# Two transformer layers on one core: stages of their own with barriers, or one ordered program with boundary steps among attention units

**Profiler page.** The page is one execution under the profiler, slowest core; times in us unless marked ns, Lnnn a source line. Parts: engine busy times, 40 slices in busy tenths (PEclk is TensorE's granted clock), DMA queues, the critical chain, the costliest instruction groups (busy, mean ns, idle before and its releaser), DMA issues. The chain is left out here.

```text
span 1628.9 us, 32306 instructions
## 1 busy us (share of the span) xinstructions
PE 1392.8 (86%) x13008; PEld 577.2 (35%) x13008; DVE 1290.4 (79%) x1850; ACT 1063.1 (65%) x1196; POOL 281.5 (17%) x554
## 2 busy tenths in 40 slices
PE   3469999999999577888658999999999999999757
PEld 2223434344433233455512333333333323332445
DVE  3778888888885268877669999999999999994362
ACT  2617777777778255644216888888888888889322
POOL 1522313132322212222100000000000000000341
PEclk9759999999999689989857999999999999999888
DMA  3521111110100000002210000000000000000000
GB/s 108 137 91 30 30 36 34 31 43 23 43 4 3 1 0 1 0 1 87 89 39 21 22 22 22 22 22 22 22 22 22 22 22 22 2 3 3 1 26 26
DMA packets 42256, 47.86 MB, mean 29 GB/s; under 512 B 11264, under 2 KB 26496, under 8 KB 41984
## 3 DMA queue, kind: packets, MB, share of 16 engines
q1 hardware_dynamic: 41680, 45.32, 9.3%
q10 hardware_dynamic: 432, 0.53, 0.1%
HBM read 30.22 MB, written 15.47 MB: 28 GB/s over the span
## 5 line engine op out<-in xcount | busy, mean ns | idle before, releaser
L339 DVE TENSOR_REDUCE l_negp<-l_ps 128x2 f32<-128x1024 f32 (+2 forms) x832 | 952.2, 1181 | 74.0 <-PE l_ps L395 35.6
L309 ACT ACTIVATE l_pT<-l_ps 128x1024 f32<-128x1024 f32 (+1 forms) x832 | 819.8, 992 | 200.4 <-PE l_ps L411 171.3
L432 PE MATMUL l_ps<-l_pT,l_vs 128*32 128x256 f32 (+3 forms) x6640 | 512.2, 384 | 2.1 <-POOL l_pT L276 1.5
L389 PE MATMUL l_ps<-Ks,Qs 48*128 48x512 bf16 (+3 forms) x1792 | 334.8, 374 | 55.9 <-DVE l_negp L339 24.0
L411 PE MATMUL l_ps<-Qs,Ks 51*128 51x512 bf16 (+3 forms) x1792 | 319.4, 365 | 15.5 <-DVE l_negp L339 8.8
L432 PEld LDWEIGHTS l_ps<-l_pT,l_vs 128*32 128x32 f32 x6640 | 134.2, 108 | 167.7 <-issue 138.1
L411 PEld LDWEIGHTS l_ps<-Qs,Ks 51*128 51x128 bf16 x1792 | 81.0, 93 | 316.1 <-issue 148.5
L389 PEld LDWEIGHTS l_ps<-Ks,Qs 48*128 48x128 bf16 x1792 | 88.3, 94 | 215.7 <-ACT l_pT L309 91.4
L276 POOL TENSOR_SCALAR_AFFINE_SELECT l_pT<-l_pT 128x512 f32<-128x512 f32 x128 | 81.1, 635 | 302.5 <-ACT l_pT L309 302.4
L263 POOL CAST l_parts<-l_negm 128x16 bf16<-128x16 f32 x64 | 12.6, 196 | 430.6 <-DVE l_negm L344 427.4
L749 PE MATMUL m_ps<-m_three,wx 128*128 128x512 f32 x112 | 61.7, 687 | 16.8 <-DVE m_three L911 16.4
(11 more groups left out here) (130 smaller groups left out, 1166.5 us busy)
## 6 DMA issues: line engine op xcount, KB each, us to landing
Qs<-scr_q SPq DMA_DIRECT2D x128, 64.0 KB
Ks<-scr_k SPq DMA_DIRECT2D x64, 96.0 KB
Qs<-scr_q SPq DMA_DIRECT2D x128, 32.0 KB
Ks<-scr_k SPq DMA_DIRECT2D x64, 64.0 KB
scr_q<-a_part SPq DMA_DIRECT2D x8, 384.0 KB, 3.7
scr_k<-a_part SPq DMA_DIRECT2D x8, 384.0 KB, 3.9
scr_q<-m_three SPq DMA_DIRECT2D x4, 768.0 KB, 3.5
scr_k<-m_three SPq DMA_DIRECT2D x4, 768.0 KB, 4.3
```

The source lines that it names most:

```text
L309: act.activation(dst, src, ACT.Exp, scale=SCALE).then_inc(exped, 1)
L339: dve.tensor_reduce(dst, src, AX_X, ALU.max, negate=True).then_inc(reduced, 1)
L389: last = pe.matmul(outs[par], Qs[s][r:r + MROW, h2, qt * P:(qt + 1) * P], Ks[s][r:r + MROW, h2, at:at + w], start=True, stop=True)
L432: last = pe.matmul(pv_ps[q % 2][32 * h:32 * h + 32, a:a + wide], vs[g % 2][:, kt, h, :], pT[m % PRING][:, h, a:a + wide], start=n == first ...
```

**Old kernel.**

| | before |
|---|---|
| median of 3 runs | 1631.87 us (1630.77 to 1632.95) |
| profiled execution, its own time | 1630.6 us |
| span of the profile | 1628.9 us |
| TensorE busy | 1392.8 us (86%) |
| VectorE busy | 1290.4 us (79%) |
| ScalarE busy | 1063.1 us (65%) |
| GpSimd busy | 281.5 us (17%) |

**Task.**

```python
x = L0_attn_x                                           # (4, 1024, 128) float32
x = _layernorm(x + _L0_attn_ref(x, ...), axis=-1)
x = _layernorm(x + _L0_ffn_ref(x, ...), axis=-1)
x = _layernorm(x + _L1_attn_ref(x, ...), axis=-1)
x = _layernorm(x + _L1_ffn_ref(x, ...), axis=-1)
# _L0_attn_ref, in short
xn = _ln(x, g_attn, b_attn)
q, k, v = ...(xn @ qkv_w + qkv_b)
attn = softmax(causal(q @ k.T / sqrt(8))) @ v
attn = attn @ out_w + out_b
x = x + attn
xs, vs = _ln(x, g1, b1), 0
for _ in range(8):
    u = tanh(attn @ w_ctx + xs @ w_x + b_inl)
    vs = vs + 0.1 * (u - xs - vs)
    xs = xs + 0.1 * vs
x = x + xs
x = x + (gelu(_ln(x, g2, b2) @ ff_w1 + ff_b1) @ ff_w2 + ff_b2)
# _L0_ffn_ref: x @ weight.T + pooled(x) @ disha; _L1_attn_ref: plain attention; _L1_ffn_ref: relu(x @ W1 + b1) @ W2 + b2
```

**Change tried.** All stages become one block. A list, `program.order`, holds every entry (steps of the boundary stages and units of the attentions), sorted by a tick, and each engine walks through the same list. The barriers between stages are gone; the semaphores that remain hand over single buffers.

- The first and the last stage are written anew as waves over whole batches of 1024 tokens, in the manner of the middle stage, without loops.
- The first 8 steps of batch 0 of the middle and of the last stage stand among the last 24 key units of the attention before, one step every third unit. Batches 1 to 3 follow 8, 13 and 18 steps behind batch 0 in the middle stage, 8, 10 and 12 in the last.
- The leading max units of the second attention stand among the last steps of the middle stage, two a step.
- PSUM is one ring for all. A batch holds its two banks from its first to its last step, and the attention units use those of the three slots that no batch holds.
- The exp tiles share their memory with the work buffers of batches 1 and 2. The scaled scan weights are made on GpSimd early, and no more on VectorE between the stages.

The core of the diff:

```diff
-FREE = 1
-LAG = 5
...
-def retire(nc, taken):
-    with nc.Block() as block:
-        @block.sync
-        def _(sp):
-            for s in taken:
-                sp.sem_clear(s)
...
+    def order(self, layer):
+        start = self.end[0] if layer else 0
...
+        ahead = longest + 10
+        out = []
+        for i in range(start, self.end[layer]):
+            out += [(i, ("key", i)), (i - ahead, ("max", i))]
...
+    def load(sp, g):
+        layer, at = divmod(g, NGRP)
+        if at % NG == 0:
+            sp.wait_ge(handed.written[layer][at // NG], 32)
+        load_group(sp, scr[layer], slots, loaded[layer], at)
+    def sync(sp, entry):
+        if entry[0] == "load":
+            if entry[1] == 0:
+                sp.wait_ge(handed.ones_set, NG)
+            else:
+                sp.wait_ge(keyed, u.end[0])
+            for g in range(entry[1] * NGRP, entry[1] * NGRP + NG - 1):
+                load(sp, g)
...
+    def scalar(act, entry):
+        if entry[0] == "key":
+            g, m, pairs = u.key_unit[entry[1]]
+            lo, layer = u.step[m][3], g // NGRP
+            if entry[1] == u.first_unit[layer * NGRP]:
+                act.wait_ge(handed.written[layer][1], 32)
+                act.wait_ge(handed.written[layer][2], 32)
+                act.wait_ge(handed.v_mm[layer], 3)
...
+FIRST_STEPS = ["norm", "root", "scale", "turn", "q", "k", "v"]
...
+        def left(s):
+            dve.wait_ge(s_first[s], b + 1)
+            dve.scalar_tensor_tensor(out=rest[s][b], in0=bank[b], scalar=C(("bq0", "bk0")[s]), in1=parts[b][:, s, 0, :],
+                                     op0=ALU.add, op1=ALU.subtract).then_inc(s_rest[s], 1)
+        def third(s):
+            dve.wait_ge(s_second[s], b + 1)
+            dve.tensor_tensor(parts[b][:, s, 2, :], rest[s][b], parts[b][:, s, 1, :], ALU.subtract)\
+                .then_inc(s_parted[s], 1)
+        if name == "norm":
+            dve.wait_ge(x_in[b], 16)
+            ln.stats(dve, b, x[b])
+        elif name == "scale":
+            ln.scale(dve, b, x[b], n_tm[b])
+        elif name == "q":
+            if b == 0:
+                dve.wait_ge(small_in, 32)
+            left(0)
+        elif name == "k":
+            third(0)
+            left(1)
+        elif name == "v":
+            third(1)
+            dve.wait_ge(v_mm, b + 1)
+            dve.wait_ge(s_parted[1], b + 1)
+            dve.tensor_tensor(rows(v[b]), rows(bank[b]), R("bv0").unsqueeze(1).to_broadcast([P, QT, P]), ALU.add)\
+                .then_inc(v_made, 1)
...
+            if b in SHARED:
+                act.wait_ge(handed.weighed, steps_before)
...
+LAST_STEPS = (["turn_attn", "out", "norm5", "scale5", "turn5"] + [("up", j) for j in range(4)]
+              + [("down", i) for i in range(4)] + ["norm6", "scale6"])
...
+SHARED = (1, 2)
+RING = 3
+LEAD = 24
+PACE = 3
+MID_AT = (0, 8, 13, 18)
+LAST_AT = (0, 8, 10, 12)
+class Program:
+    def __init__(self, units):
+        out = [(b + i, 0, -b, ("first", name, b)) for i, name in enumerate(FIRST_STEPS) for b in range(B)]
+        at = len(FIRST_STEPS) + B
+        out.append((at - 3.5, 1, 0, ("load", 0)))
+        attn = [units.order(layer) for layer in range(2)]
+        at -= attn[0][0][0]
+        out += [(at + tick, 1, n, entry) for n, (tick, entry) in enumerate(attn[0])]
+        end = at + units.end[0]
+        def batches(stage, steps, offsets, end):
+            for b, off in enumerate(offsets):
+                for i, name in enumerate(steps):
+                    s = off + i
+                    t = end - LEAD + PACE * s if PACE * s < LEAD else end + 10 + s
+                    out.append((t, 2, b, (stage, name, b)))
+            return end + 10
+        mid = batches("mid", MID_STEPS, MID_AT, end)
+        free = mid + MID_AT[0] + len(MID_STEPS)
+        done = mid + MID_AT[-1] + len(MID_STEPS)
+        out.append((free - 0.5, 1, 0, ("load", 1)))
+        first_key = done + 1.5
+        out += [(first_key + (tick if tick > 0 else tick / 2), 1, n, entry) for n, (tick, entry) in enumerate(attn[1])]
+        end = first_key + units.end[1] - units.end[0]
+        batches("last", LAST_STEPS, LAST_AT, end)
+        self.order = [x[-1] for x in sorted(out, key=lambda x: x[:3])]
+        self.slot, self.before = {}, {}
+        held, had, at = {}, [None] * (RING + 1), 0
+        ends = {"first": FIRST_STEPS[-1], "mid": MID_STEPS[-1], "last": LAST_STEPS[-1]}
+        for entry in self.order:
+            if entry[0] in ends:
+                stage, name, b = entry
+                if b not in held:
+                    held[b] = stage
+                    self.before[stage, b] = had[b]
+                if name == ends[stage]:
+                    had[b] = (held.pop(b), b)
+            elif entry[0] in ("key", "max", "turn_max", "turn_out"):
+                at = next(s for s in ((at + n) % RING for n in range(1, RING + 1)) if s not in held)
+                self.slot[entry], self.before[entry] = at, had[at]
+                had[at] = entry
...
+        own = sb("own", [P, 2, 4, SEQ])
+        shared = sb("shared", [P, 2, 4, SEQ])
+        work = [own[:, 0], shared[:, 0], shared[:, 1], own[:, 1]]
+        pT = [shared[:, i // 2, 2 * (i % 2):2 * (i % 2) + 2, :].rearrange("p a (h c) -> p (a h) c", c=CH)
+              for i in range(GH)]
+        ps = ctx.enter_context(nc.psum_tensor("ps", [P, 8 * BANK], F32))
+        bank = [ps[:, 2 * b * BANK:2 * (b + 1) * BANK] for b in range(B)]
...
-        taken = []
-        first_stage(nc, taken, W, C, R, scr[0:2], slots, loaded[0], written[0], x_in, x_tm, v_tm, ident[:, :], roots)
-        attention(nc, taken, "l0", True, scr[0:2], scr_m[0], slots, loaded[0], written[0], 2 * 16 * NLOOP + FREE, v_tm, attn_tm,
-        retire(nc, taken)
-        middle_stage(nc, [], W, C, R, scr[2:4], slots, loaded[1], written[1], x_tm, v_tm, attn_tm, ident[:, :],
-        attention(nc, [], "l1", False, scr[2:4], scr_m[1], slots, loaded[1], written[1], 2 * 16, v_tm, attn_tm,
-        last_stage(nc, [], W, C, R, out, x_tm, attn_tm, ident[:, :], roots)
...
+                for entry in program.order:
+                    if entry[0] in stages:
+                        stages[entry[0]].sync(sp, *entry[1:])
+                    else:
+                        attn.sync(sp, entry)
```

More of the change, by code:

```diff
@@ L2 @@
 from concourse import mybir
+from collections import namedtuple
 from contextlib import ExitStack
@@ L132, in load_group @@
                     .then_inc(loaded[u], 16)
[L135 to L165, removed]
@@ L168, in attention @@
[L168 to L269, removed]
-            def mask(m):
-                g, n = divmod(m, NS)
-                lo = steps[n][2]
-                pool.wait_ge(exped, step_last[m] + 1)
@@ new lines, in slot_free @@
+    def slot_free(pe, entry):
+        if place.before[entry] is None:
+            return
+        kind, i = place.before[entry]
+        if kind == "max":
+            pe.wait_ge(reduced, i + 1)
+        elif kind == "key":
+            pe.wait_ge(exped, i + 1)
+        elif kind == "turn_max":
+            pe.wait_ge(max_copied, i + 1)
+        elif kind == "turn_out":
+            pe.wait_ge(normed, i + 1)
+        elif kind == "first":
+            pe.wait_ge(handed.v_made[0], i + 1)
+        elif kind == "mid":
+            pe.wait_ge(handed.v_made[1], i + 1)
+        else:
+            pe.wait_ge(handed.out_made, i + 1)
@@ new lines, in tensor @@
+    def tensor(pe, entry):
+        if entry[0] == "max":
+            g, qh, pairs, qt, part, at, w, causal = u.max_unit[entry[1]]
+            s = g % NG
+            if entry[1] == u.first_unit[g]:
+                pe.wait_ge(loaded[g // NGRP][s], LOADS * (g % NGRP // NG + 1))
+            if entry[1] == 0:
+                pe.wait_ge(halved, 8 * 16)
+            slot_free(pe, entry)
+            to = slot(entry)
+            for i, h2 in enumerate(pairs):
+                outs = [to[:, par, i * w:(i + 1) * w] for par in range(2)]
+                for par in range(2):
+                    r = ROWS * par
+                    last = pe.matmul(outs[par], Qs[s][r:r + MROW, h2, qt * P:(qt + 1) * P],
+                                     Ks[s][r:r + MROW, h2, at:at + w], start=True, stop=True)
+                if causal and at + w == (qt + 1) * P:
+                    for j in range(2):
@@ L387, in _ @@
                         for par in range(2):
                             r = ROWS * par
-                            last = pe.matmul(outs[par], Qs[s][r:r + MROW, h2, qt * P:(qt + 1) * P],
-                                             Ks[s][r:r + MROW, h2, at:at + w], start=True, stop=True)
-                        if causal and at + w == (qt + 1) * P:
-                            for j in range(2):
-                                for par in range(2):
-                                    r = ROWS * par
-                                    last = pe.matmul(outs[par][:, w - P:w], id2[r:r + ROWS, j, :], mask2[r:r + ROWS, j, :],
```

(148 more changed lines are left out.)

1339 lines of the change are left out of this document (595 added, 744 removed).

**Forecast.** The prediction took TensorE and VectorE as nearly full inside the attentions, with time to gain only at four borders where engines wait. Gains of 15 + 16 + 28 + 25 = 84 us gave 1548 us, range 1508 to 1588.

**After the run.** Change in run time: -5.3%.

The kernel took 1544.88 us (median of 4 runs, 1543.06 to 1547.02) against 1632.14 us before: a ratio of 0.9467 with a 95% interval of 0.945 to 0.9483, 87 us less. The profiled execution took 1544.8 us for a span of 1543.1 us.

A forecast was written before the change was run, and what follows sets the result against it.

The forecast's parts named there:

- Start: Before the first attention: VectorE begins once batch 0 landed, no barrier, k's remainders leave GpSimd; 15 us gain.
- The 16: Middle stage: 43 wave steps instead of 48 save 31 us, the longer causal tail costs about 15; net 16 us.
- The 28: Lead of the second attention: its maxima fill gaps of the last middle steps, stretching those by about 10 us; net 28 us.
- The 8 us of border: Between middle stage and second attention: 8 us before the leading maxima, counted as saved.
- Last stage: After the second attention: about 80 us of wave steps remain of some 117, the tail grows by 12; net 25 us.
- The strongest way to the other side: Tails and mixed lead: waiting boundary steps hold up units, TensorE falls to half clock; about 1645 us, slower given 0.03.

**Why the prediction was right, and where its terms were off.**

The forecast was 1548 us, range 1508 to 1588; measured were 1544.88 us. Its mechanism, that the attentions stay as they are and the borders give the time, holds: first to last maximum took 421.3 us before and 421.0 after in the causal attention, and 617.6 and 616.9 us from first exp to last maximum in the other. The terms were off in size: the start gave 20.2 us more than forecast, the middle with the leading maxima 12.5 less and the last stage 6.9 less. These errors cancelled, and that the sum came out within 4 us is luck.

**Main cause.** Two things make the 87 us, in nearly equal parts. With all barriers put back, the leading maxima behind the middle stage and no steps in the tails, the kernel took 1590.58 us: barriers and order are worth 45.7 us, 22.9 of them at the start and 23.3 around the middle stage; at the end they gave nothing. The other 40.8 us come from what was rewritten inside the stages: timed by when the maxima and the exps begin and end, 12.3 us in the first stage, 19.6 in the last and 8.2 around the middle stage. In the first and the last stage one wave of four batches in place of two passes is a large part of it: with the waves cut into two passes of two batches on top of that, the kernel took 1628.19 us, 37.6 us more, against 1632 for the kernel before. How large is not shown, since that run gave back 7.9 of the 12.3 us in the first stage and 27.2 us in the last, more than the 19.6 gained there; its passes have two batches in flight where the loops had four chunks. The part that the change seems to be about, steps of the next stage among an attention's last units, is worth nothing: without it the kernel took 1545.12 us.

**Start: forecast 15 us, measured 35.2.** This is the term that was mis-sized most. The forecast put 15 us on three things together: VectorE begins when batch 0 has landed, no barrier stands before the attention, and VectorE takes over GpSimd's share of k. The first alone was worth nearly that: with one barrier behind the loads the first maximum came 12.4 us later. The second comes on top: a barrier between first stage and attention adds 10.5, as it waits until SyncE has issued the loads of groups that the first units don't need and, behind them, the stage's last stores. The third is not seen: with one of k's two subtractions back on GpSimd the first maximum came 0.8 us later in a single run, since the first products waited for the loads of the keys either way. The remaining 12.3 us are the first stage's new form, which had no term; two passes give back 7.9 of them, and 4.4 stay open.

**Middle stage and leading maxima: forecast 16 + 28, measured 31.5 together.** The 16, for five wave steps less, failed at the price of the tail. The five steps were 27.5 us less of middle stage, near the forecast's 31, but the tail, from the last maximum to the last exp, grew by 23.3 us, not 15, so that 4 us are left, about the spread. The forecast priced the tail as work added to two busy engines. Work was the smaller part: ScalarE had 8.5 us more to do and was idle for 17.2 us where it had been idle for 2.2. All engines follow one list, a mask of the attention stood on GpSimd behind a norm's root that waited for VectorE, TensorE stood 3.45 us, and its clock fell.

The 28 were 30 us of maxima and 8 of border, less 10 for stretched steps; 17.4 came. With the maxima behind the middle stage the kernel took 1562.24 us: there the maxima took 29.7 us, and the steps without them were 12.3 us shorter. VectorE was idle for 14.55 of 20 us in the last steps of that run, but the steps and the maxima still made each other wait. The 8 us of border were too many: in the kernel before 3.2 us passed from the end of VectorE's last instruction of the middle stage to the first maximum (833.2 to 836.4 us), and 0.9 us with all barriers put back.

Some 8 us around the middle stage are neither order nor barriers: the middle stretch with its tail is 345.0 us with all barriers and no overlap, against 353.2 before. Of these, 4.4 lie at the border in front: before, 4.9 us passed from the end of the last attention output to the first transposition, in which VectorE scaled the scan weights, and 0.5 us in the kernel with all barriers, where GpSimd had made them. Another 2.3 are the shorter border behind the stage. What the two barriers around this stage cost by themselves no run shows.

**Last stage: forecast 25 us, measured 18.1.** The forecast counted 117 us from the last exp to the end, where the trace of before has 122.0, and priced the wave's steps at 4 us each, which no row gave: the wave after the attention took 90.8 us, not the forecast's 80. The tail grew by 13.1 us, as forecast (12). The gain is the new form of the stage: with all barriers back and no steps in the tail, tail and last stage together took 127.0 us against 146.6 before. It would have been better to leave the steps out of the tail: without them, and without barriers, the two took 123.7 us, 4.8 less than with them. ScalarE was busy for 24.25 of 25 us in the tail without steps, and with them for 30.64 of 38.4: the steps took its time and brought waits as well.

**The strongest way to the other side** was stalls and half clock in tails and lead, 1645 us. Its mechanism is there: in the causal tail the granted clock was 0.60 in one window of 5 us and 0.66 in another, and four scan products took 3.68 us where they take 1.95 at full clock. But the whole growth of this tail was 23.3 us. In the mixed lead the clock fell too, to 0.66 from 770 to 780 us and to 0.50 from 795 to 800, yet the lead before had stood at 0.50 as well, and the middle stretch came out 54.8 us shorter. In the second tail the clock remained at 1.00, and in the whole span the mean granted clock rose from 0.929 to 0.963. The Trainium skill, page "TensorE: Matmul & The Clock Gate", section "What's actually happening", says that the clock has two levels, 1.2 and 2.4 GHz, and follows how busy TensorE has been; the trace agrees, with 3.68 against 1.95 us for the same products and a granted clock of 0.60 in the 5 us after a window in which TensorE had been busy for 1.36 of 5.

**What to carry to other kernels.**

A barrier cost here what the slowest queue had still to do, also the queue that only issues DMAs for later: 12.4 us behind the loads and 10.5 behind the first stage. A stage cut into passes empties the engines where the passes meet: TensorE had 1.54 us of work in 15 there, and two passes of two batches cost 35 us in two short stages, though part of that may be the fewer batches in flight. Before steps of the next stage are put among an attention's last units, look whether that tail has an idle engine in every wait: here TensorE and ScalarE were full and one in-order queue served both kinds of work, and the tails grew by about what the next stages lost (23.3 against 27.5 us, and 13.1 against 8.4). Work of an idle engine fits better: VectorE's maxima among steps that left it 14.55 of 20 us free gave 17.4 us.

**What the runs showed of the hardware.**

Issuing a load took SyncE 0.4 to 0.5 us (3.06 or 4.00 us for 8, 2.39 for 6), so that the 42 loads of three groups occupied its queue for 17.5 us, from 56.9 to 74.4 us in the kernel with all barriers.

In the first stage of before, VectorE and GpSimd made the same subtractions side by side:

```profile
42.67 5.48 DVE L586 TENSOR_TENSOR a_q<-a_q,a_part 128x512 f32<-128x512 f32 x4
```

```profile
41.76 5.84 POOL L586 TENSOR_TENSOR a_k<-a_k,a_part 128x512 f32<-128x512 f32 x4 [13.93 <-ACT a_part L574]
```

That is 1.37 us for one of 128x512 on VectorE, while in the changed kernel, with GpSimd out of it, one of 128x1024 takes 1.21 us (its result is bf16, not float32). How long one takes alone and beside the other engine stands in the trace of before itself, in the second subtraction, whose result is bf16 (duration ns min/median/max):

```profile
L590 DVE TENSOR_TENSOR a_part<-a_q,a_part x8: 677/679/1639, 48.1 to 81.5; 128x512 bf16<-128x512 f32 x8
L590 POOL TENSOR_TENSOR a_part<-a_k,a_part x8: 1144/1352/1598, 49.4 to 85.2; 128x512 bf16<-128x512 f32 x8
```

In each pass the first three of VectorE's four begin before GpSimd's first and take 0.68 us; the fourth begins while GpSimd's runs and takes 1.64. The Trainium skill, page "SBUF — State Buffer", section "SBUF: two separate sides", says that a VectorE operation with two SBUF inputs and a GpSimd operation that reads SBUF exclude each other for a whole instruction. The trace agrees: beside GpSimd VectorE's takes 1.64 instead of 0.68 us, and GpSimd's up to 1.60 instead of 1.14. In the changed kernel with a part of k on GpSimd, GpSimd's subtraction of 128x1024 took 2.55 us where it began during one of VectorE's, and 2.12 or 2.13 otherwise. What this cost the first stage of before as a whole is not shown.
